# A recommendation tower on one core: products turned through DRAM, nine looked-up tables, other layouts

**Trace summary.** One profiled execution on the slowest core, in us unless ns is written; L12 is line 12 of the kernel. 1 busy time (PEld: TensorE's weight loads), 2 busy tenths in 40 slices (PEclk: granted clock), 3 DMA queues, 4 the chain that ended last, 5 costly groups with the idle time before them and its releaser, 6 DMA issues.

```text
span 416.0 us, 14851 instructions
## 1 busy us (share of the span) xinstructions
PE 340.9 (82%) x6232; PEld 314.8 (76%) x6232; DVE 257.3 (62%) x650; ACT 165.0 (40%) x395; POOL 279.6 (67%) x295
## 2 busy tenths in 40 slices
PE   0269628889998999899799989899789989997487
PEld 0268527889788978897689969897689878895475
DVE  0659955865688368934686567835595668652321
ACT  1236233453535253625353343525372535443132
POOL 6777605777777777777777777777777777777000
PEclk9979767899998999899898999899899999998659
DMA  3998493252514132324226242624223432122000
GB/s 71 233 246 244 126 79 63 54 102 63 112 50 106 53 107 62 73 79 109 58 55 96 62 104 58 90 61 110 63 58 94 81 91 50 44 50 60 9 2 1
DMA packets 25032, 34.65 MB, mean 83 GB/s; under 512 B 8047, under 2 KB 18799, under 8 KB 25015
## 3 DMA queue, kind: packets, MB, share of 16 engines
q1 hardware_dynamic: 15798, 15.52, 20.2%
q0 software_dynamic: 9216, 18.89, 16.8%
q10 hardware_dynamic: 2, 0.01, 0.0%
HBM read 34.39 MB, written 0.01 MB: 83 GB/s over the span
## 4 chain that ended last, share of the span: by engine, by line
PE 30%; POOL 30%; issue 17%; ACT 8%; DVE 6%; DMA 5%; SPq 2%; POOLq 1%; ACTq 0%
POOL rows L315 30%; PE bank_c L361 7%; PE bank_oh L380 5%; PE bank_oh L381 5%; ACT Z L534 4%; DMA stage<-tbl_dram 3%; DVE onehot L620 3%; PE bank_x L339 2%; PE bank_m L413 2%; PE bank_m L414 2%; PE bank_m L417 2%; DMA rows<-tbl_dram,idx 2%; DVE tab_low L607 2%; ACT XT L514 2%; ACT XT L525 1%
## 5 line engine op out<-in xcount | busy, mean ns | idle before, releaser
L315 POOL DMA_INDIRECT rows<-tbl_dram,idx x288 | 278.8, 968 | 104.6 <-issue 85.9
L620 DVE TENSOR_SCALAR onehot<-ids_b,row_id 125x256 fp32r<-125x256 int32 x512 | 157.5, 378 | 13.7 <-DMA ids_b<-ids_onehot_dram 11.8
L380 PE MATMUL bank_oh<-onehot,tab_high 125*128 125x256 f32 x512 | 142.8, 312 | 26.6 <-DVE tab_low L607 18.0
L381 PE MATMUL bank_oh<-onehot,tab_low 125*128 125x256 f32 x512 | 137.9, 302 | 0.0
L380 PEld LDWEIGHTS bank_oh<-onehot,tab_high 125*128 125x128 f32 x512 | 108.1, 211 | 29.3 <-issue 27.6
L381 PEld LDWEIGHTS bank_oh<-onehot,tab_low 125*128 125x128 f32 x512 | 108.5, 212 | 0.0
L361 PE MATMUL bank_c<-XT 128*26 128x26 f32 x4096 | 57.9, 198 | 22.3 <-issue 12.6
L361 PEld LDWEIGHTS bank_c<-XT 128*26 128x26 f32 x4096 | 48.3, 110 | 35.3 <-issue 24.9
L514 ACT COPY XT<-bank_oh 128x256 f32<-128x256 f32 x64 | 38.2, 715 | 84.2 <-PE bank_oh L381 84.0
L525 ACT COPY XT<-bank_x 128x512 f32<-128x512 f32 (+1 forms) x32 | 35.3, 1102 | 52.7 <-PE bank_x L339 52.7
L629 DVE COPY G<-bank_c 128x416 f32<-128x416 f32 x32 | 28.4, 886 | 40.2 <-PE bank_c L361 40.1
(11 more groups left out here) (52 smaller groups left out, 366.8 us busy)
## 6 DMA issues: line engine op xcount, KB each, us to landing
ids_b<-ids_onehot_dram SPq DMA_DIRECT2D x16, 512.0 KB, 8.9
rows<-tbl_dram,idx POOLq DMA_INDIRECT x288, 2.5
stage<-tbl_dram SPq DMA_DIRECT2D x8, 448.0 KB
stage<-W_dram SPq DMA_DIRECT2D x6, 256.0 KB
rows<-dense_dram SPq DMA_DIRECT2D x16, 64.0 KB
stage<-tbl_dram SPq DMA_DIRECT2D x8, 52.0 KB
idx<-ids_dram SPq DMA_DIRECT2D x16, 13.0 KB
stage<-W_dram SPq DMA_DIRECT2D x1, 190.0 KB
```

Of the source, the lines that this page charges most:

```text
L315: nc.gpsimd.indirect_dma_start(out=rows[:, j, at, :], out_offset=None, in_=tables[f - 1], in_offset=bass.IndirectOffsetOnAxis(ap=idx[:, j, ...
L380: nc.tensor.matmul(out, tab_high[0:KROWS, t, k, :], moving, start=(k == 0), stop=False)
L381: last = nc.tensor.matmul(out, tab_low[0:KROWS, t, k, :], moving, start=False, stop=(k == KT - 1))
L620: nc.vector.tensor_scalar(onehot[0:KROWS, at % OH_RING, :], ids_b[0:KROWS, t, :], row_id[0:KROWS, k:k + 1], None, ALU.is_equal).then_inc(o ...
```

**Old kernel.**

- time, median of 3: 417.54 us (416.55 to 418.45)
- profiled execution, span: 416.0 us
- PE busy: 340.9 us, 82%
- PEld busy: 314.8 us, 76%
- DVE busy: 257.3 us, 62%
- ACT busy: 165.0 us, 40%
- POOL busy: 279.6 us, 67%
- mean granted TensorE clock: 0.917
- DMA: 34.65 MB, mean 83 GB/s

**Task.**

```python
# dense: 2048 x 128, ids: 2048 x 26, each table: rows x 128, all float32
e = jnp.stack([tables[f][ids[:, f]] for f in range(26)], axis=1)
combined = jnp.concatenate([dense[:, None, :], e], axis=1)          # 2048 x 27 x 128
inter = jnp.einsum('bfd,bgd->bfg', combined, combined)
iu, ju = jnp.triu_indices(27, k=1)
h = jnp.concatenate([dense, inter[:, iu, ju], dense], axis=1)       # 128 + 351 + 128
h = jnp.maximum(h @ W_top1 + b_top1, 0.0)                           # 607 x 512
h = jnp.maximum(h @ W_top2 + b_top2, 0.0)                           # 512 x 256
y = h @ W_top3
```

**Modification.** G now holds the full 27 x 27 products. One DMA writes G to a DRAM scratch, and 12 DMAs read it back with the pairs on the partitions: a row of 14 products to the right of the diagonal for each feature, wrapped around, which holds each pair (some twice; W_top1's rows are put in the same order, with zeros for the doubles, outside the kernel). The transposes of G and Z and the copies between them are gone. A ninth table of 1,000 rows is looked up in place of gathered, so 17 features are gathered. Row numbers are loaded once, the gathers are written out without a loop, and the dense features come transposed from DRAM. The features in XT stand in the order of the banks. Rows go through two banks, and ScalarE alone empties them. The order of the steps on the engines changes as shown. Layer 3 gives its outputs on the partitions.

```diff
-ONEHOT_BANKS = [(5, 6), (11, 13), (17, 20), (25, 26)]
-ROW_BANKS = [(0, 1, 2, 3), (4, 8, 12, 16), (7, 10, 15, 18), (9, 14, 19, 24), (21, 22, 23)]
-ROWS_ON_DVE = (1, 3)
...
+ROW_BANKS = [(1, 2, 3, 4), (7, 8, 9, 10), (12, 14, 15, 16), (18, 19, 22, 23), (24,)]
+ONEHOT_FEATS = [5, 6, 11, 13, 17, 20, 21, 25, 26]
+ROW_FEATS = [f for group in ROW_BANKS for f in group]
+N_ROWS = len(ROW_FEATS)
+ORDER = [0] + ROW_FEATS + ONEHOT_FEATS
...
+KTS = [8] * 9 + [10] * (N_OH - 9)
...
+WIDE = (FEATS + 1) // 2
+Z_FIRST = [0, 9, 18]
+Z_COUNT = [9, 9, FEATS - 1 - 18]
+Z_ROWS = [c * WIDE for c in Z_COUNT]
+Z_ONE = Z_ROWS[2]
+Z_SIZE = [Z_ROWS[0], Z_ROWS[1], Z_ONE + 1]
+def pair_rows():
+    base = [sum(FEATS - 1 - i for i in range(c)) for c in range(FEATS)]
+    seen, tiles = set(), []
+    for first, count in zip(Z_FIRST, Z_COUNT):
+        rows = []
+        for f in range(first, first + count):
+            for k in range(1, WIDE + 1):
+                a, b = (f, f + k) if f + k < FEATS else (f + 1, f + k - FEATS)
+                lo, hi = sorted((ORDER[a], ORDER[b]))
+                new = (lo, hi) not in seen
+                seen.add((lo, hi))
+                rows.append(base[lo] + hi - lo - 1 if new else None)
+        tiles.append(rows)
+    assert len(seen) == PAIRS
+    return tiles
...
-        bank_t = [bank_c[0], bank_c[1], bank_m[0], bank_m[1]]
-        bank_r = [bank_x[0], bank_x[1], bank_m[0], bank_m[1]]
...
+            def turn_products(n):
+                sp.wait_ge(g_evac, n * 4 + 6)
+                sp.dma_start(prods, G_flat).then_inc(g_out, 16)
+                sp.wait_ge(z_low_ready, n + 1)
+                sp.wait_ge(g_out, n * 16 + 16)
+                step = (FEATS + 1) * QUADS
+                flat = prods.rearrange("p n -> (p n)")
+                for t in range(3):
+                    for s in range(COLS):
+                        at = (32 * s * FEATS + Z_FIRST[t] * (FEATS + 1)) * QUADS
+                        src = flat[at:at + Z_COUNT[t] * step].rearrange("(f r) -> f r", r=step)
+                        src = src[:, QUADS:(WIDE + 1) * QUADS]
+                        src = src.rearrange("f (k q) -> f k q", q=QUADS)
+                        sp.dma_start(zt[0:Z_ROWS[t], t, s * QUADS:(s + 1) * QUADS],
+                                     src).then_inc(z_in, 16)
...
+            for i in range(SUBS):
+                n, j = divmod(i, 2)
+                if i == 0:
+                    pool.wait_ge(idx_ready[0], 16)
+                if i == 2:
+                    pool.wait_ge(idx_ready[1], 16)
+                for g in range(XB):
+                    if n:
+                        pool.wait_ge(x_done, (i - 2) * XB + g + 1)
+                    for at in range(ROW_AT[g], ROW_AT[g + 1]):
+                        nc.gpsimd.indirect_dma_start(
+                            out=rows[:, j, at, :], out_offset=None, in_=tables[ROW_FEATS[at] - 1],
+                            in_offset=bass.IndirectOffsetOnAxis(ap=idx[:, i, at:at + 1], axis=0),
+                        ).then_inc(rows_ready[j][g], 16)
...
-            def transpose_rows(n, j):
-                at = 0
-                for g, feats in enumerate(ROW_BANKS):
-                    gathers = len(feats) - (g == 0)
-                    if g == 0:
-                        pe.wait_ge(dense_ready[j], n * 16 + 16)
-                    pe.wait_ge(rows_ready[j][g], n * (16 * gathers) + 16 * gathers)
-                    if g == len(bank_r):
-                        pe.wait_ge(x_evac_act, n * (2 * X_ACT) + (X_ACT * j + 1))
-                    for i in range(len(feats)):
-                        last = nc.tensor.transpose(bank_r[g % 4][:, i * SUB:(i + 1) * SUB],
-                                                   rows[:, j, at, :], ident[:, :])
-                        at += 1
-                    last.then_inc(x_done, 1)
-            def interactions(n, j, h):
-                if h == 0:
-                    pe.wait_ge(x_evac_act, n * (2 * X_ACT) + X_ACT * (j + 1))
-                    pe.wait_ge(x_evac_dve, n * (2 * X_DVE) + X_DVE * (j + 1))
-                    if j == 0:
-                        pe.wait_ge(oh_evac, n * OB + OB)
-                if j == 0 and h == 1:
-                    pe.wait_ge(c1_free, n + 1)
-                if j == 1:
-                    pe.wait_ge(g_evac, n * 4 + (h + 1))
-                for q in range(HALF_QUADS):
-                    for s in range(COLS):
-                        at = (s * 2 * HALF_QUADS + h * HALF_QUADS + q) * FEATS
-                        last = nc.tensor.matmul(
-                            bank_c[h][32 * s:32 * s + FEATS - 1, q * (FEATS - 1):(q + 1) * (FEATS - 1)],
-                            XT[:, j, at + 1:at + FEATS], XT[:, j, at:at + FEATS - 1],
-                            start=True, stop=True, tile_position=(0, 32 * s))
-                last.then_inc(gram_done, 1)
+            def transpose_rows(n, j, g, first=False):
+                here = 16 * len(ROW_BANKS[g])
+                pe.wait_ge(rows_ready[j][g], n * here + here)
+                if not first or g > 1:
+                    pe.wait_ge(x_evac, n * (2 * XB) + (XB * j + g - 1))
+                for i, at in enumerate(range(ROW_AT[g], ROW_AT[g + 1])):
+                    last = nc.tensor.transpose(bank_x[(XB * j + g) % 2][:, i * SUB:(i + 1) * SUB],
+                                               rows[:, j, at, :], ident[:, :])
+                last.then_inc(x_done, 1)
+            def interactions(n, j):
+                pe.wait_ge(x_evac, n * (2 * XB) + XB * (j + 1))
+                if j == 0:
+                    pe.wait_ge(oh_evac, n * OB + OB)
+                    pe.wait_ge(xt_dense, n + 1)
+                for h in range(2):
+                    pe.wait_ge(g_evac, n * 4 + (2 * j + h + 1))
+                    for q in range(HALF_QUADS):
+                        for s in range(COLS):
+                            at = (s * 2 * HALF_QUADS + h * HALF_QUADS + q) * FEATS
+                            x = XT[:, j, at:at + FEATS]
+                            last = nc.tensor.matmul(
+                                bank_c[h][32 * s:32 * s + FEATS, q * FEATS:(q + 1) * FEATS],
+                                x, x, start=True, stop=True, tile_position=(0, 32 * s))
+                    last.then_inc(gram_done, 1)
...
-            def transpose_g(n):
-                pe.wait_ge(g_evac, n * 4 + 4)
-                for k, pairs in enumerate(T_PAIRS):
-                    for i, c2 in enumerate(pairs):
-                        both = G[:, 2 * c2:2 * c2 + 2, :].rearrange("p c q -> p (c q)")
-                        last = nc.tensor.transpose(bank_t[k][:, i * P:(i + 1) * P], both, ident[:, :])
-                    last.then_inc(t_done, 1)
-            def transpose_z(n):
-                pe.wait_ge(t_evac, n * 4 + 4)
-                pe.sem_inc(z_go, 1)
-                for t, (c0, size) in enumerate(Z_TILES):
-                    for s in range(COLS):
-                        at = (t % 2) * BLOCK + s * QUADS
-                        last = nc.tensor.transpose(bank_c[t // 2][0:size, at:at + QUADS],
-                                                   Z[:, s, c0:c0 + size], ident[0:QUADS, 0:QUADS])
-                    if t:
-                        last.then_inc(zt_done, 1)
...
+                interactions(n, 0)
                 if not last_block:
                     lookup(n + 1, 0)
-                interactions(n, 1, 0)
-                interactions(n, 1, 1)
-                t = 1
-                for before, stage_of in zip(OH_BEFORE, (transpose_g, transpose_z, layer1, layer2, layer3)):
-                    if stage_of == layer3 and not last_block:
-                        transpose_rows(n + 1, 0)
-                    while t < before and not last_block:
+                    lookup(n + 1, 1)
+                for g in range(XB):
+                    transpose_rows(n, 1, g)
+                interactions(n, 1)
+                if not last_block:
+                    for t in range(2, N_OH):
                         lookup(n + 1, t)
-                        t += 1
-                    stage_of(n)
-            pe.wait_ge(consts_ready, 3)
+                        if t % 2 or t == N_OH - 1:
+                            transpose_rows(n + 1, 0, t // 2 - 1)
+                layer1(n)
+                layer2(n)
+                if not last_block:
+                    for g in range(N_OH // 2, XB):
+                        transpose_rows(n + 1, 0, g)
+                layer3(n)
...
+            def rows_to_xt(n, j, g):
+                act.wait_ge(x_done, n * (2 * XB) + (XB * j + g + 1))
+                k = len(ROW_BANKS[g])
+                src = bank_x[(XB * j + g) % 2][:, 0:k * SUB].rearrange("p (f b) -> p f b", f=k)
+                nc.scalar.copy(xt_feat[j][:, 1 + ROW_AT[g]:1 + ROW_AT[g + 1], :], src).then_inc(x_evac, 1)
+            def dense_in(n):
+                act.wait_ge(dense_ready, n * 16 + 16)
```

(154 more changed lines are left out.)

318 lines of the change are left out of this document (131 added, 187 removed).

**After the run.** Slower: a run takes 6.4% more time than it did.

The changed kernel takes 443.92 us (median of 4, 443.45 to 445.96) against 417.71 us (median of 4) measured beside it: ratio 1.064, 95% interval 1.059 to 1.070, slower. The profiled execution has a span of 441.6 us against 416.0 us.

The account below looks back on a forecast made before the run. TensorE was to become the pacer at 43.6 us a block, in place of the gathers. From 417.5 us, 4 less in the loop, 4 more at the ends and 7 more in the last block gave 424 us, range 401 to 438 us.

Parts of the forecast that it names:

- 4 us less in the loop: Seven blocks of the loop: TensorE needs 43.6 us a block, 0.6 us less than before, 4 us over seven blocks.
- 4 us more at the ends: At the kernel's ends: the ninth table's load, split and one-hots add 4 us.
- 7 us more in the last block: Last block: the turn is exposed, about 13 us (a guess) for the former 5.9 us, 7 us more.
- The gathers pace the old loop: Old loop: 36 gathers of 1.23 us take 44.2 us a block; TensorE is just behind with 41 us.
- TensorE's work and the new stalls: Changed loop: 39.6 us of TensorE work plus stalls of 3 us and 1 us; TensorE paces at 43.6 us a block.
- The stall at the two banks that ScalarE empties: Second half's rows: copies of some 5.5 us against 2.5 us of transposes stall TensorE 3 us.
- The waits between the layers: The three layers stand without lookups between them, costing TensorE another 1 us a block.
- The turn hides under seven lookups: In the loop: the scratch turn should hide under seven lookups, about 14 us.
- The other side: Stalls fall into slack, gathers issue faster; seven blocks at 41 us save 22, ends cost 9: about 404 us; faster 0.39.

**Why the prediction was wrong.**

The direction was right, with 0.52 on slower against 0.39 on faster; the size was not: 424 us was forecast, 443.9 us measured, outside the range. The forecast was added up from 4 us less in the loop, 4 us more at the ends and 7 us more in the last block. The spans, cut at the first products of each block, give 25.6 us more: 16.5 us before block 1 starts, 4.2 us in the six blocks after it, 4.9 us in the last. So two steps failed: the ends, put at 4 us, and the turn of the products, taken as hidden in the loop.

**The main cause** is the turn of the products through DRAM together with the ninth looked-up table: with both lessened the kernel took 405.2 us, 38.7 us less. The two were varied against each other, the turn by reading back three of the twelve pieces (6.9 us less of SyncE's issuing; the layers then compute on products of which three quarters are wrong), the table by gathering it again:

| | twelve reads | three reads |
|---|---|---|
| nine tables | 443.9 us | 424.6 us |
| eight tables | 448.7 us | 405.2 us |

The turn's nine further reads cost 19 us with nine tables and 43.5 us with eight. The ninth table costs 19 us where the turn is short, and gives 5 us back where it is long (3.0 us by the spans), because its lookups cover part of the turn: they save more in the loop than they cost before block 1. With both lessened the kernel stands 11 us below the kernel before, measured beside it at 416.4 us. It reads back only a quarter of the products, so this is what the rest of the change could give with a shorter turn, not the time of a kernel that computes the right thing. By place: the ninth table accounts for most of the 16.5 us before block 1, the turn for the last block (39.5 us with three reads, 45.0 us with twelve, 40.1 us before) and for the loop's loss (43.65 us a block with three reads, 45.6 us with twelve, 44.9 us before).

Point by point:

- *The gathers pace the old loop, 44.2 us a block, with TensorE just behind.* Right in the mechanism, 0.7 us low in the size. The old block took 44.9 us, which is 36 gathers at 1.25 us (45.0 us), and GpSimd waited 0.9 us for TensorE from 100 to 370 us.
- *TensorE's work and the new stalls come to 43.6 us a block.* Right without the turn: with three reads and nine tables a block took 43.65 us, in which TensorE was busy for about 40 us (41.3 of the 45 us from 165 to 210 us; 39.6 us was forecast). The stall at the two banks that ScalarE empties was put at 3 us and is 2.5 us; giving two of its copies to VectorE took off 0.45 us a block and moved nothing that could be measured. The waits between the layers were put at 1 us and are 0.7 us.
- *The turn hides under seven lookups, about 14 us.* This step failed in the loop. From the last copy of G to the rounding of Z it is 14.7 us (186.1 to 200.8 us), then TensorE waits 0.9 us for the rounded part and 0.5 us for the remainder. With the turn shortened the block lost 1.9 us, 11.6 us over six blocks: the waits and some 0.3 us behind them, where layer 1 to the next block's first products took 10.9 us in place of 11.7. With eight tables and twelve reads the waits were 3.0 us a block, and that stretch took 13.2 to 14.3 us; together they are nearly all of the 6.0 us a block that three reads took off. In the last block the turn was guessed at 13 us and took 14.3 us, 8.4 us more than the steps that it replaces; but the part of the block in front of it took 14.6 us in place of 18.5, so that block grew by 4.9 us, where 7 us had been forecast.
- *The ends cost 4 us more for the ninth table's load, split and one-hots.* This is the term that missed most: 16.5 us (12.3 to 15.2 us in four other traces with nine tables and twelve reads). The split and eight one-hots on VectorE are indeed 3.7 us. TensorE stands in the loop's entry until all weights are split, and the first products start 5.8 us later; with eight tables and the same wait they start 1.0 us later, so 4.9 us of it come with the ninth table. And block 0 took 63.5 us in place of 52.8 (55.2 us with eight tables). In it TensorE stood still for 12.4 us in the middle of the first products and twice for about 2 us in the second, 16.3 us in all against 9.3 us before; the granted clock was 0.50 to 0.60 in the 5 us stretches from 60 to 80 us. With eight tables block 1 started 13.2 us earlier, at 109.9 us in place of 123.1 (6.6 to 11.9 us against other traces with nine tables), so the larger part of the 16.5 us belongs to the ninth table. Why it costs so much more than the 3.7 us of VectorE's work is only in part known: 4.9 us before the first products, some 1.9 us for one lookup more in block 0, and a share of the stall that differs from trace to trace.
- *What the stall in block 0 is.* TensorE waits for its next instructions. The stall comes after the same 181 matmuls in every trace with nine tables and after the same 196 in the kernel before and in those with eight, in the code at the head of the loop, while the DMA engines are full with the row numbers that go to all 128 partitions; with that transfer moved behind it, it fell from 12.4 to 1.1 us, where the eight other traces have 5.4 to 12.4 us. One packet of the instruction queue lands between 72 and 73 us, and TensorE goes on at 75.0 us; in all nine traces such a packet landed 2 to 3 us before TensorE went on, be it at 60.8 or at 72.3 us. The Trainium skill, Runtime: NRT & Kernel Launch, section Instruction fetch mechanics, says that code is fetched by DMA in blocks of 16 KiB. The trace agrees: its twelve packets of this queue hold 0.20 MB, some 16 KB each. The same section of the Trainium skill says that a taken branch to code outside the window stalls until the block is there. Whether a branch plays a part here no run shows, since the stall stands 181 matmuls behind the loop's entry. Moving the transfer gained nothing, since the next lookups need it (8.9 us of waiting for one-hots in place of the stall). How much of the growth from 7.6 us before to 12.4 us is the change's doing is open: it was 6.0 to 9.6 us in four other profiled executions whose code up to there was the same or nearly so. What the wait at the loop's entry costs by itself is open too; moving it alone left TensorE waiting for the dense copies until 59.1 us.
- *The other side, a loop at 41 us for 404 us.* It did not happen with this turn and this table. (Its ends are put at 9 us and those of the forecast at 11; with 11 it would be 406 us.) With eight tables and three reads it came near: 42.0 us a block and 405.2 us, but not for the reason given, that gathers without their loop are issued faster: they still take 1.25 us each. There the gathers could be outrun by 3 us a block, because their 360 us count over the run and not in each block, and because GpSimd does not wait 16.3 us for its row numbers in the start as it did before: its last gather starts at 368.8 us in place of 384.0. No term of the prediction has this wait.

**What to carry to other kernels.**

Price a transfer that is to hide under other work as a chain of issue, flight and the rounding behind it, and compare it with its cover in the same unit: here 14.7 us and 1.8 us of rounding behind it stood against about 15 us of lookups and transposes, and with one lookup less a block took 1.7 to 2.4 us more. Work that is added as cover is paid for in full once the transfer is shortened, so vary both before judging either. And count the first pass of a loop apart from the others: it took 18 us more than a later one (8 us before the change), and no average of the loop shows it.

**What the hardware showed.**

- Twelve reads of 126 or 112 rows of 256 B took SyncE 9.1 us to issue, one every 0.77 us, in the loop and at the end nearly alike. The issuing was the largest part of the turn; in the last block the DMA engines were 14% busy over it (414 to 426 us).
- The row numbers of the lookups, the same kilobytes sent to all 128 partitions, kept the DMA engines full at a low rate, 86 GB/s. The DMA of the changed kernel from 200 to 212 us:

```profile
DMA packets 990, 1.03 MB, mean 86 GB/s; under 512 B 80, under 2 KB 961, under 8 KB 990
...
q1 hardware_dynamic: 934, 0.91, 84.5%
```

- A wait of TensorE can cost about twice its length. From layer 1's first matmul on Z to the next block's first products the same work took 10.9 us where TensorE had not waited for Z (with three reads, with eight or nine tables alike), 11.7 us behind waits of 0.6 to 1.5 us (nine tables, twelve reads; 0.5 us of it a second wait) and 13.2 to 14.3 us behind waits of 2.2 to 3.5 us (eight tables, twelve reads). The granted clock was 1.00 from 201.7 to 213.4 us in the changed kernel and 0.87 from 241.2 to 254.4 us in the one with eight tables, behind a wait of 3.5 us; there the matmuls of layer 1 follow each other every 0.21 us from 243.2 to 246.2 us and every 0.12 us after that.
- Without its loop GpSimd still starts a gather every 1.25 us, 0.94 us busy and 0.30 us between.
